# First stages of a fused eight-step network as one block: masked keys by parity, 32-row scores, 1024-wide clips, tail inside the loop

### Which function is being tuned?

```python
q = proj(layernorm(x), Wq, bq); k = proj(ctx, Wk, bk); v = proj(ctx, Wv, bv)
scores = clip(einsum('bhsd,bhtd->bhst', q, k) / 4, -50, 50)
scores = clip(where(mask == 1, scores, -10000), -50, 50)
probs = softmax(scores); probs = probs / (probs.sum(-1) + 1e-8)
delta = clip(residual_scale, 0, 0.3) * (einsum('bhst,bhtd->bhsd', probs, v) @ Wo.T + bo)
x = x + (delta - mean(delta)) / sqrt(var(delta) + 1e-5) * gamma + beta
```

### What does the change do?

The start block is gone and its work is in l0. Loads go out in the order x (two halves), ctx, weights; the eight small ones are issued by ScalarE. The keys are written twice instead of once per head: with the even heads' rows kept and with the odd ones', by VectorE out of the projection's bank. A score matmul contracts over 32 rows (two heads, one of them zeroed), and four row groups write to four banks in turn. A "set" is 8 heads x 128 keys x 256 queries, so there are 16 sets with two clips and two exponentials of 1024 columns each; the clip writes straight to where the exponential works in place. The value matmuls of 8 heads come together, with the four column groups in turn. The projections of the second half, the transposes, normalization and output projection of batches 0 and 1 stand between later sets; the normalization has four operations instead of seven. The norm's statistics for l1 are taken as x is written. GpSimd sets constants and adds beta only.

```diff
@@ -347,274 +300,401 @@
...
-    kT = area(k.SC, 2048, KC, TOK)
-
-
-    keys = [[area(k.SC, 4096, 8, S), area(flat(k.ctx), 0, 8, S)], [area(flat(k.xn), 0, 8, S), area(flat(k.xnT), 0, 8, S)]]
+    kpar = [area(k.SC, 2048 * (1 + i), KC, TOK) for i in range(2)]
...
+    delta = area(k.WA, 4096, NT, D)
+    probs = area(k.WB, 4608, 4, 8 * S)
+    sums = area(k.WB, 12800, 4, TOK)
...
+    def halves(n):
+        return slice(n * HALF, (n + 1) * HALF)
+
+    def pair_of(n):
+        return k.psum[:, n % 3 * 1024:(n % 3 + 1) * 1024]
...
-            k.clear_other(sp)
+            load(sp, k, k.x[:, 0:4, :], w["x"][:, 0:4, :], "x")
+            load(sp, k, k.x[:, 4:NT, :], w["x"][:, 4:NT, :], "x_late")
+            load(sp, k, k.ctx[:], w["ctx"], "ctx")
+            load(sp, k, k.WA[:, 0:2048], w["l0_w"], "l0")
...
         def _(pe):
+            pe.wait_ge(ident_ready, 1)
+            wait_weights(pe, k, "ctx")
+            for t in range(NT):
+                wait_slot(pe, cT_ready, t, 2)
+                for c in range(KC):
+                    last = nc.tensor.transpose(bank[4 + t % 2][:, c * P:(c + 1) * P], k.ctx[:, t, c * P:(c + 1) * P], k.ident[:])
+                last.then_inc(cT_full, 1)
             wait_weights(pe, k, "l0")
...
+            def scores(i):
+                b, c, tc = i // 4, i // 2 % 2, i % 2
+                n, first = divmod(b, 2)
+                if tc == 0 and first == 0:
+                    pe.wait_ge(k_ready, 4 * (n + 1))
+                    pe.wait_ge(q_ready, 2 * n + c + 1)
+                if i == 1:
+                    pe.wait_ge(q_ready, 2)
+                if 2 * i + 1 >= 3:
+                    pe.wait_ge(clip_done, 2 * i - 1)
+                for par in range(2):
+                    for r in range(4):
+                        at = (4 * i + r) % 6
+                        last = nc.tensor.matmul(bank[at][:, par * S:(par + 1) * S],
+                                                kpar[par][32 * r:32 * (r + 1), c, b * S + tc * P:b * S + (tc + 1) * P],
+                                                qT[32 * r:32 * (r + 1), c, b * S:(b + 1) * S], start=True, stop=True)
+                        if par == 1:
+                            last.then_inc(scores_full, 1)
+
+            def values(m):
+
+                b, c = divmod(m, 2)
+                pe.wait_ge(v_ready, b + 1)
+                pe.wait_ge(exp_done, 4 * (m + 1))
+                if m:
+                    pe.wait_ge(sums_ready, m)
+                for half in range(2):
+                    for tc in range(2):
+                        for r in range(4):
+                            h = 4 * half + r
+                            last = nc.tensor.matmul(bank[6][32 * r:32 * (r + 1), half * S:(half + 1) * S],
+                                                    v1[:, 2 * b + tc, 8 * c + h, :],
+                                                    probs[:, (2 * m + tc) % 4, h * S:(h + 1) * S], start=(tc == 0), stop=(tc == 1))
+                            if half == 1 and tc == 1:
+                                last.then_inc(pv_done, 1)
...
+            def beside(i):
+
+                if i == 0:
+                    pe.wait_ge(v_ready, 2)
+                    keys(1, 0, 7)
+                elif i == 1:
+                    pe.wait_ge(k_ready, 6)
+                    keys(1, 1, 7)
+                elif i == 2:
+                    pe.wait_ge(k_ready, 8)
+                    queries(1, 0, 7)
...
+                else:
+                    b, step = divmod(i - 6, 4)
+                    if step == 0:
+                        if b == 0:
+                            pe.wait_ge(v_ready, 4)
+                        else:
+                            pe.wait_ge(o_used, b)
+                        turn_sums(2 * b, 7)
+                    elif step == 1:
+                        pe.wait_ge(heads_ready, 2 * b + 1)
+                        turn_sums(2 * b + 1, 7)
+                    elif step == 2:
+                        turn_heads(b, 7)
+                    else:
+                        output(b, 7)
+
+            keys(0, 0, 2)
+            keys(0, 1, 3)
             ln_pe(k, s)
-            for g in range(4, 8):
-                project(g, v["wq"], k.xnT)
...
+            queries(0, 0, 4)
+            queries(0, 1, 5)
+            value_rows(0, 6)
             scores(0)
+            value_rows(1, 7)
+            for i in range(SETS):
+                if i + 1 < SETS:
+                    scores(i + 1)
+                if i >= 2 and i % 2 == 0:
+                    values(i // 2 - 1)
+                beside(i)
+            values(SETS // 2 - 1)
+            turn_heads(2, 7)
+            pe.wait_ge(clip_done, 2 * SETS)
+            turn_sums(6, 0)
+            turn_sums(7, 1)
+            output(2, 7)
+            turn_heads(3, 2)
+            output(3, 3)
...
+            wait_weights(dve, k, "x")
+            for t in range(4):
+                nc.vector.bn_stats(k.ln_stats[:, t, :], k.x[:, t, :])
+            wait_weights(dve, k, "x_late")
+            for t in range(4, NT):
+                last = nc.vector.bn_stats(k.ln_stats[:, t, :], k.x[:, t, :])
+            chain.done(last)
+            ln_dve(k, s, have_stats=True)
...
+            def masked_keys(g):
+                n, c = divmod(g, 2)
+                dve.wait_ge(kproj_full, g + 1)
+                for par in range(2):
+                    src = bank[7] if n else bank[2 + c]
+                    nc.vector.tensor_scalar(kpar[par][:, c, halves(n)], src[:], v["bk"][:, c:c + 1], parity[:, par:par + 1],
+                                            ALU.add, ALU.mult).then_inc(k_ready, 1)
...
+            def clip(n):
+                i, j = divmod(n, 2)
+                b, tc = i // 4, i % 2
+                dve.wait_ge(scores_full, 2 * n + 2)
+                if i >= 4 and j == 0:
+                    dve.wait_ge(pv_done, 4 * ((i - 4) // 2 + 1))
+                nc.vector.tensor_scalar(probs_of(n), pair_of(n), -200.0, hi[:, 2 * b + tc:2 * b + tc + 1],
                                         ALU.max, ALU.min).then_inc(clip_done, 1)
 
...
+                src = bank[at][:].rearrange("p (h d) -> p h d", d=32)
+                chain.done(nc.vector.tensor_scalar(z[:, 0, :], src[:, :, A_HD], 1e-8, None, ALU.mult))
+                chain.done(nc.vector.tensor_tensor(z[:, 0, :], src[:, :, A_HD], z[:, 0, :], ALU.add))
+                chain.done(nc.vector.reciprocal(z[:, 1, :], z[:, 0, :]))
...
+            def scaled(b, at):
+                dve.wait_ge(o_full, b + 1)
+                nc.vector.scalar_tensor_tensor(delta[:, 2 * b:2 * b + 2, :], bank[at][:].rearrange("p (t d) -> p t d", t=2), rsc[:],
+                                               bors[:].unsqueeze(1).to_broadcast([P, 2, D]), ALU.mult, ALU.add
+                                               ).then_inc(o_used, 1)
+                dve.wait_ge(o_used, b + 1)
+                for t in (2 * b, 2 * b + 1):
+                    last = nc.vector.bn_stats(stats[:, t, :], delta[:, t, :])
+                return last
...
+            def add(t0):
+                dve.wait_ge(std_ready, t0 // 4 + 1)
+                chain.done(nc.vector.reciprocal(rstd[:, t0:t0 + 4], std[:, t0:t0 + 4]))
+                for t in range(t0, t0 + 4):
+                    last = nc.vector.scalar_tensor_tensor(k.x[:, t, :], delta[:, t, :], rstd[:, t:t + 1], k.x[:, t, :],
+                                                          ALU.mult, ALU.add)
+                chain.done(last)
+                for t in range(t0, t0 + 4):
+                    nc.vector.bn_stats(k.ln_stats[:, t, :], k.x[:, t, :])
+
+            clip(0)
+            clip(1)
+            value_rows(1)
+            for i in range(1, SETS):
+                clip(2 * i)
+                clip(2 * i + 1)
+                if i in (1, 2):
+                    masked_keys(1 + i)
+                elif i in (5, 6):
+                    value_rows(i - 3)
+                elif i >= 7:
+                    b, step = divmod(i - 7, 4)
+                    if step < 2:
+                        normalize(2 * b + step, 7)
+                    elif step == 3:
+                        last = scaled(b, 7)
+                        if b == 1:
+                            chain.done(last)
+                            variance(0)
+            normalize(5, 7)
+            centered(0)
+            normalize(6, 0)
+            normalize(7, 1)
+            scaled(2, 7)
             dve.wait_ge(beta_added, 1)
-            for t in range(NT):
-                nc.vector.scalar_tensor_tensor(k.x[:, t, :], delta[:, t, :], k.ln_rstd[:, t:t + 1], k.x[:, t, :],
-                                               ALU.mult, ALU.add)
+            add(0)
+            chain.done(scaled(3, 3))
+            variance(4)
+            centered(4)
+            add(4)
...
+            chain.done(nc.gpsimd.memset(v1[:, :, :, A_HD:32], 0.0))
+            nc.gpsimd.memset(v1[:, :, :, A_HD:A_HD + 1], 1.0).then_inc(ones_ready, 1)
```

(200 more changed lines are left out.)

116 lines of the change are left out of this document (29 added, 87 removed).

### Where does the old version spend its time?

How to read it: one execution, slowest core, us unless ns; L and a number is a source line. 1 busy time by engine, 2 the same in 40 slices (tenths; PEclk the granted TensorE clock), 3 DMA queues, 4 the chain that set the end, 5 groups by cost and what they waited for, 6 DMA issues and landing times. The chain is left out here.

```text
span 1938.9 us, 24443 instructions
## 1 busy us (share of the span) xinstructions
PE 1712.5 (88%) x8667; PEld 1290.0 (67%) x8667; DVE 1238.9 (64%) x2617; ACT 941.2 (49%) x1599; POOL 647.2 (33%) x493
## 2 busy tenths in 40 slices
PE   6995998999997989898997699579998499999998
PEld 3664655666664467677774366358887389999998
DVE  3456457777763189889896355755455776666666
ACT  2541234555543388888885222132221265665654
POOL 3630000000001044545445111035442076666664
PEclk8997998999997989889898899769999599999999
DMA  3003010000001000000003100000001211111000
GB/s 124 2 1 136 11 51 1 1 1 1 1 1 65 0 1 1 1 1 1 1 1 141 66 1 1 1 1 1 1 1 48 80 47 48 50 45 50 12 1 22
DMA packets 16183, 49.22 MB, mean 25 GB/s; under 512 B 3640, under 2 KB 4544, under 8 KB 14016
## 3 DMA queue, kind: packets, MB, share of 16 engines
q1 hardware_dynamic: 16064, 47.68, 7.0%
HBM read 46.62 MB, written 1.05 MB: 25 GB/s over the span
## 5 line engine op out<-in xcount | busy, mean ns | idle before, releaser
L2241 DVE SCALAR_TENSOR_TENSOR x_sb<-bank,SC_late_sb,x_sb 128x256 f32<-128x256 f32 x512 | 206.3, 476 | 128.8 <-PE bank L2172 128.8
L2277 POOL TENSOR_TENSOR l_a_lo_sb<-SC_late_sb,l_a_hi_sb 128x512 fp32r<-128x512 f32 x136 | 177.6, 1307 | 63.8 <-ACT SC_late_sb L2262 63.8
L1415 POOL MEMSET ctx_sb<- 90x2048 f32 x1 | 1.8, 1802 | 495.5 <-POOLq L820 495.5
L2172 PE MATMUL bank<-l_w_hi_sb,l_a_hi_sb 128*128 128x256 f32 x544 | 153.7, 282 | 1.1 <-DVE x_sb L2236 1.1
L2172 PE MATMUL bank<-l_w_hi_sb,l_a_lo_sb 128*128 128x256 f32 x544 | 153.9, 283 | 0.0
L2172 PE MATMUL bank<-l_w_lo_sb,l_a_hi_sb 128*128 128x256 f32 x544 | 153.9, 283 | 0.0
L2257 ACT ACTIVATE SC_late_sb<-bank 128x512 f32<-128x512 f32 x136 | 80.2, 590 | 143.2 <-PE bank L2158 143.2
L1429 POOL TENSOR_TENSOR WB_sb<-l_keyexp_sb 128x1035 f32<-128x1035 f32 x32 | 61.6, 1944 | 243.0 <-DVE WB_sb L1370 94.9
L2268 POOL TENSOR_TENSOR l_w_lo_sb<-WA_late_sb,l_w_hi_sb 128x512 fp32r<-128x512 f32 x68 | 88.6, 1304 | 116.8 <-DVE l_w_hi_sb L2194 116.8
L1481 ACT ACTIVATE WA_sb<-bank,l_negm_sb 128x1024 f32<-128x1024 f32 (+1 forms) x96 | 102.5, 1103 | 22.2 <-PE bank L1251 22.2
L2158 PE MATMUL bank<-l_xT_hi_sb,l_w_hi_sb 128*128 128x512 f32 x272 | 107.5, 395 | 0.0
(11 more groups left out here) (415 smaller groups left out, 4591.0 us busy)
## 6 DMA issues: line engine op xcount, KB each, us to landing
WA_late_sb<-experts SPq DMA_DIRECT2D x68, 256.0 KB, 2.6
WB_sb<-l_gu SPq DMA_DIRECT2D x1, 5632.0 KB, 17.7
WB_sb<-l_dn SPq DMA_DIRECT2D x1, 3072.0 KB, 24.5
ctx_sb<-ctx SPq DMA_DIRECT2D x2, 1024.0 KB, 5.3
WB_sb<-l_w SPq DMA_DIRECT2D x2, 1024.0 KB
WA_sb<-l_wq SPq DMA_DIRECT2D x1, 2048.0 KB, 10.6
WA_sb<-l_wo SPq DMA_DIRECT2D x1, 2048.0 KB, 17.6
WB_sb<-l_up_e SPq DMA_DIRECT2D x1, 2048.0 KB, 9.8
```

What stands on the lines that cost most here:

```text
L2172: last = nc.tensor.matmul(bank[4 + u % 4][:, m * D:(m + 1) * D], aT[a][:, i % R_AHEAD, t * P:(t + 1) * P], wt[b][:, i % R_SPLIT, D:2 * D], ...
L2241: last = nc.vector.scalar_tensor_tensor(k.x[:, t, :], src[:, m * D:(m + 1) * D], route[:, t, i - R_SHC:i - R_SHC + 1], k.x[:, t, :], ALU.m ...
L2277: nc.gpsimd.tensor_tensor(aT[1][:, i % R_AHEAD, ts], sq[:, g % 4, :], aT[0][:, i % R_AHEAD, ts].bitcast(F32), ALU.subtract).then_inc(a_lo_ ...
```

### How long did it take before?

| | before |
|---|---|
| median of 3 runs (lowest to highest) | 1941.71 us (1940.84 to 1942.45) |
| profiled execution, its time and its span | 1940.85 us, 1938.9 us |
| busy over the span: PE, DVE, ACT, POOL | 88%, 64%, 49%, 33% |
| 51 to 100 us: PE busy, DVE busy, granted clock | 48.65, 25.79 us, 1.00 |
| 144 to 178 us: PE busy, DVE busy, granted clock | 15.29, 29.39 us, 0.81 |
| exponential of 512 columns (ScalarE), x64 | 631 ns each |
| key masking on GpSimd, 128x256, x64 | 925 to 929 ns each |
| transposes of x for the first norm, 36.23 to 41.05 us, TensorE | 4.82 us |

### Faster or slower?

Run time went down by 3.5%.

| | before | after |
|---|---|---|
| median (lowest to highest) | 1941.53 us (1940.84 to 1942.45) | 1873.37 us (1872.57 to 1874.04) |
| span of the profiled execution | 1938.9 us | 1871.9 us |
| scores begin | 51.35 us | 30.21 us |
| last value matmul ends | 144.00 us | 96.90 us |
| next stage's norm (aggregate) begins | 177.94 us | 112.73 us |

The ratio is 0.9649, with a 95% interval of 0.9632 to 0.9665: 68.2 us less. The last three lines of the table split it by trace. The part before the scores is shorter by 21.1 us, the loop by 26.0 us (92.65 to 66.69) and the tail by 18.1 us (33.94 to 15.83); together the next stage begins 65.2 us earlier. Of the span's 67.0 us that leaves 1.8 us behind the changed stages, which I did not trace further.

A forecast was written before the change was run, and what follows sets the result against it. TensorE was taken to bound the loop. Gains of 23 us before the scores, 15 in the loop and 12 in the tail, together 50 and a little more, gave 1888 us; range 1868 to 1912 us in 8 of 10 cases.

The forecast's parts named there:

- TensorE bounds the loop before, and overlapping row groups free it: Attention loop: TensorE works without a gap, 2.92 us a pair, while VectorE waits 51.2 us; four overlapping row groups shrink scores.
- Scores shrink from 61 to 25 to 30 us: Loop, TensorE: 256 score instructions took 61 us at 0.24 each; if four row groups overlap, 25 to 30 us.
- Values stay at 32 us: Loop, TensorE: the value matmuls, 0.99 us of each pair, were counted at 32 us.
- Loop 78 us, with TensorE busy for about 75: Loop: scores, values and 20 us of projections and tail matmuls give TensorE about 75 us; 78 against 92.6, a gain of 15.
- estimate of 56 us: Loop, VectorE: clips of 41 us instead of 48.1, with masks and the tail's work beside them, about 56 us.
- add a little: Loop: VectorE's and TensorE's waits for each other in the interleaved work add a little, to 78 us.
- Prologue, a gain of 23 us: Before the scores: half the projections and GpSimd's copies leave the path; scores start at 28 us instead of 51.35.
- Tail, a gain of 12 us: Behind the loop: of 34 us, mostly VectorE, half moves between sets; about 22 us stay behind the last set.
- Statistics taken early, the next stages unchanged: After the tail: early statistics and the block that is gone give a little more; the next stages are the same.
- The way to a slower end: Loop: no row-group overlap, in-order waits exposed at every set, 10 us a set instead of 4.9; 1974 us, called unlikely.

### Why was the prediction right, and where its sum missed?

**The main cause of the outcome** (1941.53 to 1873.37 us) is that the first three stages take 65 us less, in three parts: 26.0 us in the attention loop (although it now holds work of the other two), 21.1 in front of it and 18.1 behind it. The largest part rests on score matmuls of 32 rows in four row groups that overlap. With all 128 rows contracted and nothing else changed (the banks then hold sums over several heads, so only the time counts) the kernel took 1901.15 us and the loop 92.6 us, its length before the change. With all score matmuls in one row group, same form, it took 1939.89 us, as the granted clock fell as well.

The other two parts are order above all. With the norm of x put back behind the keys the kernel took 1884.59 us. With the tail's work of the first batches put behind the loop it took 1894.41 us. Part of that last price comes from how that run does the work, in one bank: its tail took 45.1 us, where the kernel before needed 33.9. The three prices (27.8, 11.2 and 21.0 us) are each taken with the other parts in place, and need not add up.

Point by point:

- *TensorE bounds the loop before, and overlapping row groups free it.* Right. Sixteen score instructions take 1.15 us in four row groups, and 3.6 over all rows or 3.7 in one group. TensorE was busy 92.1 of 92.6 us and is busy 57.6 of 66.6 now; clips wait 4.5 us for scores instead of 51.2.
- *Scores shrink from 61 to 25 to 30 us.* The mechanism was right, the size off: 16 sets at 1.07 us are 17 us, 18 with one that ran at a lower clock.
- *Values stay at 32 us.* This step failed. They take 14.9 us, 16.1 with the last burst at a lower clock. I had taken 0.124 us as the price of a value instruction, but 0.05 of it was the 0.41 us that follows each burst of eight; bursts of 32 pay that a quarter as often. The loads are also cheaper in a long burst (0.045 us each against 0.07), and why stays open. The order of the column groups has no part in it: with the values head by head the kernel took 1874.27 us.
- *Loop 78 us, with TensorE busy for about 75.* It took 66.7, with TensorE busy for 57.6. The sum was also wrong in itself: its terms, 25 to 30 us of scores, 32 of values and 20 of projections and tail matmuls, come to 77 to 82. Measured they are 18, 16 and 23. So TensorE comes level with VectorE, whose estimate of 56 us was good (55.4 measured). The waits that were to "add a little" are no small item: VectorE stands still for 11.3 us of the loop, 3.6 of them for the output projections. With clips of 512 columns, 3.9 us more of VectorE's time, the kernel took 1879.14 us, which points to VectorE as the next limit only weakly: the runs scatter over 8 us, and in the profiled one TensorE's lower clock had a part in it.
- *Prologue, a gain of 23 us.* 21.1 measured. Scores began at 30.2 and not 28 us, as the keys began 1.9 us later behind the transposes of ctx. The prediction did not name the largest term that a run has priced: the norm of x moved ahead of the keys, and with it put back the kernel took 11.2 us more.
- *Tail, a gain of 12 us.* 18.1 measured. The rest of the tail was sized at 22 us; it took 15.8, of which VectorE is busy 13.4. The loop pays for part of that: with the tail's work put behind it, it took 56.2 us and not 66.7. That tail then took 45.1 us, in one bank and with a granted clock of 0.61 against 0.96 in the loop of the changed kernel. With the tail of the kernel before, 33.9 us, in its place the two would be 90.1 us against 82.5, so I put what the place is worth at about 8 us, an estimate.
- *Statistics taken early, the next stages unchanged.* The next stage begins 65.2 us earlier and the span is shorter by 67.0.
- *The way to a slower end*, row groups without overlap, came out as a real danger: in one row group the kernel took as long as the one before (ratio 1.0001). It was priced at 7 us a set, or 10 with exposed waits. With all 128 rows, without overlap but at the full clock, a set took 5.8 us (92.6 us for 16); in one row group it took 8.1 (129.5 us), at a granted clock of 0.74. The fall of the clock was not in the prediction.

The sum of 1888 us lies 15 us above the measured time, 11 us of it in the loop and 6 in the tail, less 2 in the prologue: the loop came out too long because scores and values were priced too high. The time is inside the range of 1868 to 1912 us.

### What carries over to other kernels?

When a matmul contracts over 32 rows only, put neighbouring matmuls in different row groups first: here 16 instructions went from 3.6 to 1.15 us, and the same small matmuls in one group gained nothing (3.7 us). Count the switches between matmul forms as well as the matmuls: here longer bursts came with half the time for the values, though the number of switches was not changed alone. Short dependent chains (a normalization, a small projection) can stand beside a loop that keeps TensorE busy. At the end they pay each wait, and here a granted clock of 0.61 to 0.82 on top. When you price such a move by putting the work back, compare the tail that you get with the one that the kernel before had: a moved tail in a worse form makes the move look better than it is.

### What did the runs show that I had not expected?

- TensorE's clock fell while it was never idle. With all scores in one row group TensorE was busy 30.00 of 30.00 us between 30 and 60 us, right behind a stretch at the full clock, and was granted 0.63 of it. The same stream of instructions over all 128 rows, busy 30.00 us in the same stretch and 29.92 of the next 30 us, kept 1.00. Between the two kernels only the rows that the score matmuls read differ, and with them the numbers that they work on. Why the clock fell stays open; that TensorE was idle is ruled out.
- The order of 32-column matmuls over the column groups made no difference (1.45 against 1.49 us for 32 loads), where the place of the rows made one of a factor of three.
- A tiny operation of VectorE waited for GpSimd. Timeline of the kernel after, in front of the loop:

```profile
19.76 4.54 POOL L635 TENSOR_TENSOR x_sb<-x_sb,WA_sb 128x2048 f32<-128x2048 f32 x1 [16.17 <-DVE xn_sb L216]
...
22.44 1.89 DVE L536 TENSOR_SCALAR l_hi_sb<-WA_sb 128x8 f32<-128x8 int32 x1
```

Eight columns took 1.89 us, where the same operation took 0.17 us before the change, and ended at 24.33 us, just as GpSimd's addition ended (24.30). With the norm of x put back behind the keys GpSimd's addition begins only at 31.53 us, and the same operation takes 0.16 us:

```profile
23.15 0.16 DVE L528 TENSOR_SCALAR l_hi_sb<-WA_sb 128x8 f32<-128x8 int32 x1
```

The wait cost nothing here, as VectorE then waited until 30.39 us for the values.
